# The first two pairs' preparation and 25 of 32 row-maximum tiles moved into the last half image of the q, k, v projection

## The chip, the cores and the metric

One core of one Trainium2 chip. The metric is the device time of one execution in microseconds (us); a kernel's number is the median of its runs.

## What is computed

A residual attention block over eight images of 32 x 32 tokens and 768 channels, with a relative position bias, 12 heads of 64:

```python
qkv = group_norm(x) @ qkv_w.T + qkv_b          # q, k, v: (8, 12, 1024, 64)
rel_h_attn = einsum('bnhwc,hkc->bnhwk', q5, rel_h)
rel_w_attn = einsum('bnhwc,wkc->bnhwk', q5, rel_w)
scores = einsum('bnqd,bnkd->bnqk', q, k) * scale + bias(rel_h_attn, rel_w_attn)
out = softmax(scores) @ v
return x + out @ proj_w.T + proj_b
```

## The kernel before, in words

The kernel has three stages. `project_qkv` makes q, k and v and stores them in DRAM; `attend` walks over 48 pairs of heads (six per image); `project_out` projects and adds x. Every engine runs its own written-out order of instructions and waits on semaphores.

**The projection to q, k, v** goes by half images of 512 tokens, 16 in all. A half image is 20 groups of 18 matmuls: 12 groups of q and k (`QK`, L347, 128x512) and then 8 groups of v (`VG`, L357, 128x384). Values are split in a high and a low part, so each product takes three matmuls. Five PSUM banks rotate (`BANKS`): a group waits for the eviction of the group five before it. ScalarE evicts the high part (L206) or v (L214), VectorE the low part (L305), and SyncE's queue (SP) stores them from four slots. The stage has a `Block` of its own: all engines leave it together, after the last stores have landed. Its weights fill the SBUF that attention's buffers take afterwards.

**Attention** needs, per pair, a preparation: TensorE multiplies q by the position tables in four chunks (`offsets`, L1051 and L1052, into `aux`), ScalarE copies them out (`copy_offs`, L715 and L717), VectorE takes the low part (`h_low`, L875). SP stores them to DRAM and reads them back shifted (`store_h`, `store_w`, `shift_h`, `load_w`, `load_h_high`). ScalarE and VectorE then build the operands (`copy_q_max` L749, `w_high` L757, `w_low` L885, `copy_k`, `copy_q`, `copy_k_crossed`, and constant rows of one-hots). From these operands comes the row maximum: 32 tiles of 128x512 per pair, each one matmul and one VectorE reduction. After the 32nd tile the maximum is reduced (L915), transposed (L1079), negated (L920) and spread by a small DMA (`load_max_rows`, L585). Only then can `local_scores` (L1093) open the first scores.

In the steady state the maximum of pair n+1 is computed among the scores of pair n (L1073, L909). For the first pair there is nothing to hide behind: its 32 tiles (L1165, reduced by L950 two tiles at a time) and the preparation of pairs 0 and 1 stand alone between the two stages.

Of the kernel before, what the change touches and what calls it, by code (L numbers as in the profile page):

```python
# [58 lines left out]
def project_qkv(nc, x_t, w_t, bias_cols, group_mean, qk_hi, qk_lo, v_rows):  # L59
# [7 lines left out]
    with ExitStack() as ctx:  # L67
        sb = lambda name, shape, dt: ctx.enter_context(nc.sbuf_tensor(name, shape, dt))
        sem = lambda name: ctx.enter_context(nc.semaphore(name))
        w_hi = sb("w_hi", [P, CB, 3 * C], F32R)  # L70
        w_lo = sb("w_lo", [P, CB, 3 * C], F32R)
        x_hi = sb("x_hi", [P, 2, CB, HALF], F32R)
        x_lo = sb("x_lo", [P, 2, CB, HALF], F32R)
        x_raw = sb("x_raw", [P, CB, T], F32)
# [38 lines left out]
        block = ctx.enter_context(nc.Block())  # L113
# [5 lines left out]
        def kv_part(tensor, c):  # L119

            n = 1 + c // CB
            return tensor[:, c % CB, n * C:(n + 1) * C]
# [4 lines left out]
        @block.sync  # L127
        def _(sp):
# [8 lines left out]
            def load_kv(c):  # L137
                if c >= 2:
                    sp.wait_ge(kv_lo_done, c - 1)
                sp.dma_start(kv_stages[c % 2], kv_part(w_rows, c)).then_inc(wkv_in[c % 2], 16)  # L140
# [7 lines left out]
            def image(i, last):  # L148
                for h in range(2):
                    n = 2 * i + h  # L150
                    for g in range(QK):
# [7 lines left out]
                        if first and g + 2 < 2 * CB:  # L159
                            load_kv(g + 2)  # L160
                        if h == 0 and g == (9 if first else 1) and not last:
                            sp.wait_ge(x_lo_done, 2 * i + 2)
                            sp.dma_start(x_raw[:, :, :], x_t[i + 1].rearrange("(p k) t -> p k t", k=CB)).then_inc(x_in, 16)
                    for g in range(VG):
# [3 lines left out]
                        sp.dma_start(dst, out_v[:, g % SLOTS, :].rearrange("p (j d) -> p j d", d=P)).then_inc(v_stored[g % SLOTS], 16)  # L168
            image(0, False)
# [3 lines left out]
            for s in range(SLOTS):  # L173
                sp.wait_ge(qk_stored[s], 32 * 2 * B * QK // SLOTS)
                sp.wait_ge(v_stored[s], 16 * 2 * B * VG // SLOTS)

        @block.scalar
        def _(act):
# [14 lines left out]
            def image(i, last):  # L193
                split_hi(2 * i + 1, 1)
                for h in range(2):
# [3 lines left out]
                    for g in range(QK):  # L199
# [3 lines left out]
                        if positive(32 * (n * (QK // SLOTS) + g // SLOTS)):  # L203
# [3 lines left out]
                                             bias=bias[:, g:g + 1]).then_inc(hi_out, 1)  # L207
                    for g in range(VG):
                        if g == (7 if isinstance(n, int) and n == 0 else 5) and h == 0 and not last:
                            deviation(i + 1)  # L210
                        if positive(16 * (n * (VG // SLOTS) + g // SLOTS)):
# [3 lines left out]
                                             ACT.Identity).then_inc(v_out, 1)  # L215
            for c in range(3):
                if c == 2:
                    deviation(0)
                act.wait_ge(wq_in[c], 16)
                nc.scalar.activation(q_part(w_hi, c), q_stages[c], ACT.Identity).then_inc(w_hi_done, 1)  # L220
# [6 lines left out]
        @block.gpsimd  # L227
        def _(pool):

            for c in range(3):  # L230
                pool.wait_ge(w_hi_done, c + 1)
                nc.gpsimd.tensor_tensor(q_part(w_lo, c), q_stages[c], words(q_part(w_hi, c)), ALU.subtract).then_inc(q_lo_done, 1)

        @block.vector
        def _(dve):
# [53 lines left out]
            def image(i, last):  # L289
                normalise(2 * i + 1, 1, i)  # L290
                for h in range(2):
# [3 lines left out]
                    for g in range(QK):  # L295
# [6 lines left out]
                        if h == 0 and g == 11 and not first and not last:  # L302
# [3 lines left out]
                                                       out_hi[:, s, :], ALU.add, ALU.subtract).then_inc(lo_out, 1)  # L306
                    if isinstance(n, int) and n == 0:
# [3 lines left out]
                    if h == 0 and not last:  # L311
                        reciprocal_deviation(i + 1)
            statistics(0)
# [8 lines left out]
        @block.tensor  # L322
        def _(pe):
# [4 lines left out]
            def image(i, last):  # L328
                for h in range(2):
                    n = 2 * i + h  # L330
                    pe.wait_ge(x_lo_done, n + 1)
                    for g in range(NG):
# [8 lines left out]
                        if g < QK:  # L341
                            out = ps[:, g % BANKS, :]
                            cols = slice(g * P, (g + 1) * P)
                            for k in range(CB):
                                a = [(w_hi, x_hi), (w_hi, x_lo), (w_lo, x_hi)]
# [3 lines left out]
                        else:  # L349
# [3 lines left out]
                            cols = slice(2 * C + c * VN, 2 * C + (c + 1) * VN)  # L353
                            for k in range(CB):
                                a = [(x_hi, w_hi), (x_hi, w_lo), (x_lo, w_hi)]
# [16 lines left out]
            image(B - 1, True)  # L372


def attend(nc, qk_hi, qk_lo, v_pairs, rel_tables, one_hots, local_hots, identity, h_scratch, h_shifted, w_scratch, den_scratch,
           rec_scratch, o_pairs, proj_w_t, shared, out_first, sems, attended):
# [16 lines left out]
    with ExitStack() as ctx:  # L393
# [5 lines left out]
        q_pair = [sb(f"q_pair{i}", [P, 2, T], F32R) for i in range(2)]  # L399
        rows = [[sb(f"{name}{i}", [P, 2, T], F32R) for name in ("k_crossed", "q_biased", "k_biased", "q_local")]  # L400
                + ([sb("q_pair2", [P, 2, T], F32R)] if i == 0 else []) for i in range(2)]
# [1080 lines left out]
```

## Time and profile before

| what | us |
|---|---|
| median of 3 runs | 3925.83 (3925.71 to 3927.69) |
| the profiled execution's own time | 3925.18 |
| its span, first to last instruction | 3923.4 |
| end of the last matmul of `project_qkv` | 1223.4 |
| start of the first `local_scores` | 1295.9 |

The last two are times from the span's start. A row of the timeline gives start and duration of one instruction or of several merged ones; in brackets stands how long the engine had been idle and what released it.

### The profile page before, as it was taken

To read this page: it belongs to the slowest core of one execution; us is meant where nothing else is said; L and a number is where in the kernel's file an instruction comes from. 1 tells how busy PE (TensorE), PEld (TensorE's weight loads), DVE (VectorE), ACT (ScalarE), POOL (GpSimd) and SP (SyncE) were. 2 spreads that over 40 slices of the span, in tenths; PEclk is the share of its full clock that TensorE was granted. 3 is DMA by queue.
4 is the path that set the end of the run, shared out by engine and by line. 5 is a ranking of instruction groups with operands and counts; after the bars stand their busy time and mean duration, and the time that the engine had idled before them with its cause. 6 is when DMAs were issued, how large, how long until landed. Compare 5 with 4: busy or idle time off the path is not lost.

```text
span 3923.4 us, 48309 instructions
## 1 busy us (share of the span) xinstructions
PE 3828.3 (98%) x17552; PEld 2549.3 (65%) x17552; DVE 2014.7 (51%) x2704; ACT 2043.5 (52%) x2004; POOL 1665.0 (42%) x675
## 2 busy tenths in 40 slices
PE   6999999999995999999999999999999999999999
PEld 5888888988984455555555555555555555548887
DVE  5222222122111766677666666676676666663332
ACT  3211211211213577777777777777777777751111
POOL 1000000000000477777777777777777777750000
PEclk9999999999997899999999999999999999999999
DMA  6243243234235677667776776677776776645554
GB/s 208 98 144 142 92 150 141 94 144 144 96 110 139 132 155 154 152 151 158 153 159 157 158 153 150 152 156 157 157 162 151 155 153 153 149 131 176 191 191 158
DMA packets 508713, 581.14 MB, mean 148 GB/s; under 512 B 290237, under 2 KB 342845, under 8 KB 502777
## 3 DMA queue, kind: packets, MB, share of 16 engines
q1 hardware_dynamic: 487104, 553.05, 54.6%
q10 hardware_dynamic: 21432, 25.81, 2.6%
q8 instruction: 102, 1.67, 0.2%
q14 instruction: 75, 0.61, 0.1%
HBM read 312.15 MB, written 277.59 MB: 150 GB/s over the span
## 4 chain that ended last, share of the span: by engine, by line
PE 63%; ACT 3%; DVE 1%; issue 1%; DMA 1%; SPq 0%; ACTq 0%; POOL 0%; DVEq 0%; POOLq 0%
PE ps_s L1111 18%; PE ps_o L1125 16%; PE aux L1073 11%; PE ps_y L1267 10%; PE ps_s L1093 4%; PE aux L1051 1%; ACT offs L717 1%; ACT prob L817 1%; PE aux L1144 1%; PE aux L1052 1%; PE aux L1079 0%; DVE half_max L950 0%; DVE prob_sum L896 0%; PE ps_s L1165 0%; DMA q_pair<-q_lo_d 0%
## 5 line engine op out<-in xcount | busy, mean ns | idle before, releaser
L699 POOL TENSOR_TENSOR prob_sum<-prob_sum,prob 128x1024 f32<-128x1024 f32 x570 | 1425.6, 2527 | 138.9 <-ACT prob L817 138.6
L909 DVE TENSOR_REDUCE half_max<-aux 128x1 f32<-128x512 f32 x1504 | 1028.9, 687 | 506.6 <-PE aux L1073 503.9
L817 ACT ACTIVATE prob<-ps_s 128x1024 f32<-128x1024 f32 x768 | 782.0, 1025 | 427.5 <-PE ps_s L1111 422.3
L1125 PE MATMUL ps_o<-prob,v 128*64 128x512 f32 x3072 | 743.6, 605 | 0.0
L1073 PE MATMUL aux<-shared 128*128 128x512 f32 x1504 | 640.6, 426 | 3.4 <-DVE half_max L909 2.2
L680 POOL MEMSET offs<- 128x128 f32 x1 | 0.2, 205 | 1197.5 <-POOLq L67 1197.5
L1111 PE MATMUL ps_s<-q_pair,k_crossed 128*128 128x512 f32 x1536 | 486.1, 397 | 0.0
L1111 PE MATMUL ps_s<-q_biased,k_biased 128*128 128x512 f32 x1536 | 480.4, 393 | 0.0
L347 PE MATMUL ps_qkv<-x_hi,w_hi 128*128 128x512 f32 x1152 | 449.9, 391 | 9.2 <-issue 9.2
L347 PE MATMUL ps_qkv<-x_hi,w_lo 128*128 128x512 f32 x1152 | 449.3, 390 | 0.0
L347 PE MATMUL ps_qkv<-x_lo,w_hi 128*128 128x512 f32 x1152 | 449.2, 390 | 0.0
L1073 PEld LDWEIGHTS aux<-shared 128*128 128x128 f32 x1504 | 281.5, 187 | 247.1 <-issue 165.4
L696 POOL TENSOR_TENSOR prob_sum<-prob 128x1024 f32<-128x1024 f32 x95 | 229.9, 2441 | 494.9 <-PE aux L1144 412.8
L206 ACT ACTIVATE out_slots<-ps_qkv,bias 128x512 fp32r<-128x512 f32 x192 | 132.1, 688 | 570.7 <-PE ps_qkv L347 570.6
L1125 PEld LDWEIGHTS ps_o<-prob,v 128*64 128x64 f32 x3072 | 186.2, 136 | 357.2 <-issue 334.7
L305 DVE SCALAR_TENSOR_TENSOR out_slots<-ps_qkv,bias,out_slots 128x512 fp32r<-128x512 f32 x192 | 142.9, 747 | 494.4 <-ACT out_slots L206 494.4
L1267 PE MATMUL ps_y<-o_hi,shared 128*128 128x512 f32 x1152 | 359.5, 393 | 4.4 <-DVE o_lo L1277 4.4
L1111 PEld LDWEIGHTS ps_s<-q_biased,k_biased 128*128 128x128 f32 x1536 | 288.8, 188 | 58.6
L1111 PEld LDWEIGHTS ps_s<-q_pair,k_crossed 128*128 128x128 f32 x1536 | 285.0, 188 | 59.0 <-issue 13.9
L357 PE MATMUL ps_qkv<-w_hi,x_hi 128*128 128x384 f32 x768 | 257.4, 335 | 0.9 <-DVE w_lo L242 0.9
L357 PE MATMUL ps_qkv<-w_hi,x_lo 128*128 128x384 f32 x768 | 256.8, 334 | 0.0
L357 PE MATMUL ps_qkv<-w_lo,x_hi 128*128 128x384 f32 x768 | 256.7, 334 | 0.0
(89 smaller groups left out, 4299.9 us busy)
## 6 DMA issues: line engine op xcount, KB each, us to landing
q_hi_d<-out_slots SPq DMA_DIRECT2D x96, 256.0 KB, 2.1
q_lo_d<-out_slots SPq DMA_DIRECT2D x96, 256.0 KB, 2.3
k_hi_d<-out_slots SPq DMA_DIRECT2D x96, 256.0 KB, 2.1
k_lo_d<-out_slots SPq DMA_DIRECT2D x96, 256.0 KB, 2.3
v_d<-out_slots SPq DMA_DIRECT2D x128, 192.0 KB, 2.1
q_pair<-q_hi_d SPq DMA_DIRECT2D x48, 512.0 KB, 5.0
q_pair<-q_lo_d SPq DMA_DIRECT2D x48, 512.0 KB, 6.8
shared<-k_hi_d SPq DMA_DIRECT2D x48, 512.0 KB, 11.3
```

Source lines behind the costliest of these rows:

```text
L305: nc.vector.scalar_tensor_tensor(out_lo[:, s, :].bitcast(F32R), ps[:, g % BANKS, :], bias[:, g:g + 1], out_hi[:, s, :], ALU.add, ALU.subtr ...
L347: last_mm = nc.tensor.matmul(out, w[:, k, cols], x[:, h, k, :], start=(k == 0 and j == 0), stop=(k == CB - 1 and j == 2))
L357: last_mm = nc.tensor.matmul(out, x[:, h, k, toks], w[:, k, cols], start=(k == 0 and j == 0), stop=(k == CB - 1 and j == 2))
L696: nc.gpsimd.tensor_tensor(prob_sum[:, e, :], prob[:, e, 0, :], prob[:, e, 1, :], ALU.add).then_inc(sums[e], 1)
L699: nc.gpsimd.tensor_tensor(prob_sum[:, e, :], prob_sum[:, e, :], prob[:, e, kb % SLOTS, :], ALU.add).then_inc(sums[e], 1)
L817: nc.scalar.activation(prob[:, e, kb % SLOTS, :], ps_s[:, e, :], ACT.Exp).then_inc(exp_done, 1)
L909: nc.vector.reduce_max(half_max[:, t:t + 1], aux[:, BANK[t] * HALF:(BANK[t] + 1) * HALF], AX_X).then_inc(max_done, 1)
L1073: mm = nc.tensor.matmul(aux[:, bank], q_max[s][:, e, qb * P:(qb + 1) * P], k_max[s][:, e, half * HALF:(half + 1) * HALF], start=True, stop ...
L1093: nc.tensor.matmul(ps_s[:, g // 2, g % 2 * HALF:(g % 2 + 1) * HALF], k_local[rows, keys], q_local[s][rows, NVAR - 1 - kb // 2, :], start=T ...
L1111: mm = nc.tensor.matmul(ps_s[:, e, cols], k[:, e, keys], q[:, e, cols], start=False, stop=(j == 1))
L1125: mm = nc.tensor.matmul(ps_o[own[e], cols], v[s][:, kb, own[e]], prob[:, e, kb % SLOTS, cols], start=(kb == 0), stop=(kb == KB - 1))
L1267: mm = nc.tensor.matmul(ps[:, g, :], w[:, k, cols], o[h][:, k, :], start=(k == 0 and j == 0), stop=(k == CB - 1 and j == 2))
```

## The change

The two stages now share one `Block`. `project_qkv` returns its engine functions instead of running them, and in its last half image (`last and h == 1`) calls `early.scalar`, `early.vector`, `early.sync` and `early.tensor` after or within its groups. Each of these performs one step of attention's preparation, chosen by the group's number `g`. `wait_for` waits until a named part of the projection is over, since SBUF is laid out anew so that the early buffers lie over parts of the projection's that are dead sooner. `aux` moves to banks of its own.

On TensorE the `offsets` chunks of pair 0 stand ahead of groups 2 to 5 and those of pair 1 ahead of groups 9 to 12; 25 row-maximum tiles stand in the last five v groups, one ahead of each k of 1 to 5. The tiles are now reduced one at a time (`first_max`), from `aux`. The 16 `one_hots` rows for k are read once into `raw` and copied by ScalarE after the projection, and `y` of `project_out` lies elsewhere and waits once for the last `o` store.

```diff
+                                if last and h == 1:
+                                    early.tensor(pe, g, k)
...
+        CHUNKS_AT = (2, 9)
+        EARLY_TILES, PER_GROUP_EARLY = QK + 3, 5
+        EARLY_DONE = (QK + VG - EARLY_TILES) * PER_GROUP_EARLY
...
+                if g == QK:
+                    wait_for(sp, "w_qk")
+                    load_max_operands(0, 0)
+                    load_hots()
+                    load_h_high(0, 0)
+                if g == QK + 1:
+                    store_h(1, 1, 0)
+                    load_crossed(0, 0)
...
+                if g in (QK, QK + 2):
+                    s = (g - QK) // 2
+                    dve.wait_ge(hots_in, 16 * 4)
+                    for e in range(2):
+                        nc.vector.tensor_copy(k_max[s][own[1], e, :], raw[own[1], :]).then_inc(max_hots, 1)
+                if g == QK + 1:
+                    wait_for(dve, "w_qk")
+                    for e in range(2):
+                        for half in range(2):
+                            w_low(0, 0, e, half)
+                if g >= EARLY_TILES:
+                    for t in range((g - EARLY_TILES) * PER_GROUP_EARLY, (g - EARLY_TILES + 1) * PER_GROUP_EARLY):
+                        first_max(t)
...
+            def first_tile(t):
+
+                e, qb, half = t // (2 * KB), t // 2 % KB, t % 2
+                if t == 0:
+                    pe.wait_ge(offs_out, 16)
+                    pe.wait_ge(h_lo_out, 8)
+                    pe.wait_ge(max_hots, 2)
+                    pe.wait_ge(max_in, MAX_IN)
+                    pe.wait_ge(q_max_copied, 1)
+                    pe.wait_ge(w_hi_done, 2)
+                if t >= 2:
+                    pe.wait_ge(max_done, t - 1)
+                nc.tensor.matmul(aux[:, half * HALF:(half + 1) * HALF], q_max[0][:, e, qb * P:(qb + 1) * P],
+                                 k_max[0][:, e, half * HALF:(half + 1) * HALF], start=True, stop=True).then_inc(tile_done, 1)
...
+            for t in range(EARLY_DONE, TILES):
+                first_tile(t)
+            pe.wait_ge(ident_in, 16)
             transpose_max(0)
             pe.wait_ge(max_done, TILES)
+            wait_for(pe, "evicted")
+            pe.wait_ge(k_local_done, 1)
             local_scores(0, 0, 0)
```

TensorE's order in the fourth v group of the last half image (g = `QK` + 3), now; the products with L385 are those that were L357, and `shared` holds `q_max` and `k_max`:

```order
L385 MATMUL ps_qkv<-w_hi_v,x_hi 128x384 [waits lo_out]
L385 MATMUL ps_qkv<-w_lo_v,x_hi 128x384
L385 MATMUL ps_qkv<-w_hi_v,x_lo 128x384
L1253 MATMUL aux<-shared 128x512 [waits max_in,q_max_copied,max_hots,w_hi_done2,h_lo_out,offs_out]
L385 MATMUL ps_qkv<-w_hi_v,x_hi 128x384
L385 MATMUL ps_qkv<-w_lo_v,x_hi 128x384
L385 MATMUL ps_qkv<-w_hi_v,x_lo 128x384
L1253 MATMUL aux<-shared 128x512
L385 MATMUL ps_qkv<-w_hi_v,x_hi 128x384
L385 MATMUL ps_qkv<-w_lo_v,x_hi 128x384
L385 MATMUL ps_qkv<-w_hi_v,x_lo 128x384
L1253 MATMUL aux<-shared 128x512 [waits max_done]
```

Before, such a group was 18 products in a row; now tile 0 with its six waits stands three matmuls into it, and the third tile waits for VectorE's first reduction.

VectorE's order before, from the last evictions of the projection to the first reductions:

```order
L305 SCALAR_TENSOR_TENSOR out_slots<-ps_qkv,bias,out_slots 128x512 [waits hi_out] x24
L67 UNCONDITIONAL_BRANCH
L1431 UNCONDITIONAL_BRANCH [waits barrier_Pool_Activation_PE_DVE_SP_release]
L866 TENSOR_TENSOR table_lo<-offs,table_hi 128x128 [waits table_hi_done]
L875 TENSOR_TENSOR offs_low<-aux,offs 64x512 [waits offs_out] x4
L939 CAST k_local<-o 128x256 [waits consts_in]
L942 CAST k_biased<-rec 64x1024 x4
```

The same engine now, from the eviction of the last k group on:

```order
L325 SCALAR_TENSOR_TENSOR out_slots<-ps_qkv,bias,out_slots 128x512 [waits hi_out]
L947 TENSOR_TENSOR offs_low<-aux,offs 64x512 [waits h_stored1,offs_out]
L947 TENSOR_TENSOR offs_low<-aux,offs 64x512 [waits offs_out]
L1030 CAST shared<-raw 64x1024 [waits hots_in]
L1030 CAST shared<-raw 64x1024
L957 TENSOR_TENSOR q_biased<-offs_low,shared 32x512 [waits w_hi_done2,group_done]
L957 TENSOR_TENSOR q_biased<-offs_low,shared 32x512
L957 TENSOR_TENSOR q_biased<-offs_low,shared 32x512 [waits w_hi_done2]
L957 TENSOR_TENSOR q_biased<-offs_low,shared 32x512
L1030 CAST shared<-raw 64x1024 [waits hots_in]
L1030 CAST shared<-raw 64x1024
L1011 TENSOR_REDUCE half_max<-aux 128x1 [waits tile_done] x32
```

The barrier between the stages is gone, and eight casts and subtractions stand between the last `h_low` and the first reduction.

SyncE's queue now, during the first three v groups (`out_slots` to `v_d` are the projection's own stores):

```order
L186 DMA v_d<-out_slots 128x3x128 [waits v_out]
L594 DMA shared<-k_hi_d 64x2x1024 [waits group_done]
L642 DMA raw<-one_hots 32x1024 x4
L599 DMA shared<-h_shifted_d 32x2x1024 [waits h_shifted]
L186 DMA v_d<-out_slots 128x3x128 [waits v_out]
L578 DMA h_d<-offs 64x1024 [waits offs_out]
L580 DMA h_d<-offs_low 64x1024 [waits h_lo_out]
L566 DMA k_crossed<-k_lo_d 64x2x1024
```

What attention loads for tile 0 (`k_hi_d`, the one-hots, `h_shifted_d`) is queued behind the store of the first v group.

## Rows read from the trace of the kernel before

**Rows 1.** The page: span, and TensorE's busy time
```profile
span 3923.4 us, 48309 instructions
PE 3828.3 (98%) x17552; PEld 2549.3 (65%) x17552; DVE 2014.7 (51%) x2704; ACT 2043.5 (52%) x2004; POOL 1665.0 (42%) x675
```

**Rows 2.** Windows of 1 us: us, engines busy, granted clock, DMA share, GB/s
```profile
1223.00:1224.00 1.00, 0.37 (x3) 0.05 (x1) 0.00 (x0) 0.49 (x1) 0.00 (x0) 1.00 0.00 0
1228.00:1229.00 1.00, 0.00 (x0) 0.00 (x0) 0.00 (x0) 0.00 (x0) 0.00 (x0) 0.65 0.19 32
...
1303.00:1304.00 1.00, 1.00 (x5) 0.81 (x4) 0.69 (x1) 0.77 (x1) 0.00 (x0) 0.80 1.07 233
...
3518.00:3519.00 1.00, 0.00 (x0) 0.00 (x0) 1.00 (x2) 0.00 (x0) 0.00 (x0) 0.82 0.00 0
3525.00:3526.00 1.00, 1.00 (x5) 0.74 (x5) 0.00 (x0) 0.00 (x0) 0.00 (x0) 0.77 0.97 360
```

**Rows 3.** Timeline of TensorE: offsets, first local scores, first product of `project_out`
```profile
1236.99 0.76 PE L1051 MATMUL aux<-q_pair,table_hi 128*128 128x512 f32 x1 [13.63 <-DMA q_pair<-q_lo_d]
...
1267.99 0.76 PE L1051 MATMUL aux<-q_pair,table_hi 128*128 128x512 f32 x1 [18.60 <-ACT offs L717]
...
1295.88 0.80 PE L1093 MATMUL ps_s<-q_local,k_local 17*128 17x512 f32 x4 [2.25 <-DMA q_local<-mx_t]
...
3519.42 0.76 PE L1267 MATMUL ps_y<-o_hi,shared 128*128 128x512 f32 x1 [4.38 <-DVE o_lo L1277]
```

**Rows 4.** Timeline of ScalarE: evictions in the projection, copies of the preparation
```profile
1190.32 0.69 ACT L206 ACTIVATE out_slots<-ps_qkv,bias 128x512 fp32r<-128x512 f32 x1 [3.39 <-PE ps_qkv L347]
1194.40 0.69 ACT L206 ACTIVATE out_slots<-ps_qkv,bias 128x512 fp32r<-128x512 f32 x1 [3.39 <-PE ps_qkv L347]
...
1201.62 0.49 ACT L214 ACTIVATE out_slots<-ps_qkv 128x384 f32<-128x384 f32 x1 [2.45 <-PE ps_qkv L357]
1204.74 0.49 ACT L214 ACTIVATE out_slots<-ps_qkv 128x384 f32<-128x384 f32 x1 [2.63 <-PE ps_qkv L357]
...
1238.29 0.59 ACT L715 ACTIVATE offs<-aux 64x512 fp32r<-64x512 f32 x1 [7.34 <-PE aux L1052]
1238.90 1.02 ACT L717 ACTIVATE offs<-aux 64x512 f32<-64x512 f32 x1
...
1248.87 1.91 ACT L749 ACTIVATE shared<-q_pair 64x2048 fp32r<-64x2048 f32 x1
1256.80 3.77 ACT L757 ACTIVATE shared<-offs_low 32x1024 fp32r<-32x1024 f32 x2 [6.02 <-DMA offs_low<-w_d]
```

**Rows 5.** Timeline of VectorE: casts, `w_low`, the last reductions, steady reductions
```profile
1244.83 2.51 DVE L942 CAST k_biased<-rec 64x1024 fp32r<-64x1024 f32 x4
1258.76 3.81 DVE L885 TENSOR_TENSOR q_biased<-offs_low,shared 32x512 fp32r<-32x512 f32 x4 [11.43 <-ACT shared L757]
...
1290.38 2.37 DVE L950 TENSOR_REDUCE half_max<-ps_s 128x2 f32<-128x1024 f32 x2 [0.23 <-PE ps_s L1165]
...
1332.11 3.46 DVE L909 TENSOR_REDUCE half_max<-aux 128x1 f32<-128x512 f32 x5 [2.04 <-PE aux L1073]
```

**Rows 6.** A window of 20 us between the stages, columns as in Rows 2
```profile
1240.00:1260.00 20.00, 4.46 (x8) 2.15 (x8) 6.00 (x10) 13.81 (x13) 0.00 (x0) 0.50 0.95 215
```

**Rows 7.** DMA issues between 1220 and 1345 us: KB each, median us to landing
```profile
v_d<-out_slots SPq DMA_DIRECT2D x2, 192.0 KB, 2.1
shared<-h_shifted_d SPq DMA_DIRECT2D x3, 256.0 KB, 4.3
v<-v_d SPq DMA_DIRECT2D x2, 512.0 KB, 10.1
```

**Rows 8.** Timeline of SyncE's queue: the four small loads of the row maximum
```profile
1293.97 2.45 SPq L585 DMA_DIRECT2D q_local<-mx_t  x4
```

**Rows 9.** The end of attention: the last `o` store, and `y`'s fifth block
```profile
3536.35 0.36 SPq L589 DMA_DIRECT2D o_d<-o  x1
3545.18 0.75 DVE L1357 SCALAR_TENSOR_TENSOR y<-ps_y,out_biases,x_res 128x512 f32<-128x512 f32 x1 [2.24 <-PE ps_y L1267]
```

More of the change, by code:

```diff
@@ L56, in words, with project_qkv @@
     return ap.bitcast(F32)
[L59 removed]
+class Early:
+    pass
+def project_qkv(nc, x_t, w_t, bias_cols, group_mean, qk_hi, qk_lo, v_rows, sems, early, ends):
     QK = 2 * CB
@@ L160, in image @@
                             load_kv(g + 2)
+                        if last and h == 0 and g == 3:
+                            early.load(sp)
+                        if last and h == 1:
+                            early.sync(sp, g)
                         if h == 0 and g == (9 if first else 1) and not last:
@@ L172, in _, with scalar @@
             image(B - 1, True)
[L173 to L178, printed above, removed]
+            for sem, count in ends["all"]:
+                sp.wait_ge(sem, count)
+        def scalar(act):
             act.sem_inc(v_out, VG)
@@ L312, in image @@
                         reciprocal_deviation(i + 1)
+                    if last and h == 1:
+                        for g in range(VG):
+                            early.vector(dve, QK + g)
             statistics(0)
@@ L630, in sync @@
+            if stage == "load":
+                return load_first()
+            if stage is not None:
+                return step_ahead(stage)
+            load_v(0, 0)
             load_max_rows(0, 0)
@@ L953, in vector @@
+            if stage is not None:
+                return step_ahead(stage)
+            for t in range(EARLY_DONE, TILES):
+                first_max(t)
+            dve.wait_ge(memsets, 2)
             negate_max(0)
+            wait_for(dve, "all")
             for t in range(AHEAD):
@@ new lines, in step_ahead @@
+            def step_ahead(g, k):
+                for n, at in enumerate(CHUNKS_AT):
+                    if k == 0 and at <= g < at + 4:
+                        if n == 0 and g == at:
+                            pe.wait_ge(tables_done, 1)
+                        offsets(n, g - at, n)
+                if g >= EARLY_TILES and k > 0:
+                    first_tile((g - EARLY_TILES) * PER_GROUP_EARLY + k - 1)
+            if stage is not None:
+                return step_ahead(*stage)
+            for t in range(EARLY_DONE, TILES):
+                first_tile(t)
```

321 lines of the change are left out of this document (176 added, 145 removed).

## The prediction, made before the changed kernel ran

> **What bounds the kernel now.** I read the page's busy times first, then the windows around the border of the first two stages, then the timelines of the engines there. TensorE is busy for 98% of the span [rows 1], so the kernel is bound by it nearly everywhere, and the only large gap that the change can touch is the one between the projection and the first pair. Its last projection matmul ends at 1223.37 (the window from 1223 shows 0.37 us of work) [rows 2]. It then waits 13.63 us for the first pair's q, later 18.60 us for copies behind ScalarE's operand building, and opens the first local scores at 1295.88 [rows 3]. The gap is thus 72.51 us, filled with 16 offset matmuls, 32 tiles and waiting. In it the clock is at half (0.50 of 2.4 GHz) [rows 6]; it returns at about 1303.4 (0.80 over the window from 1303) [rows 2].
>
> The units of the sum: a qk group takes 1194.40 - 1190.32 = 4.08 us, 0.227 us for each of its 18 matmuls of 512 columns; a v group takes 1204.74 - 1201.62 = 3.12 us, 0.173 us per matmul of 384 columns [rows 4]. Eight v groups are 24.96 us, so the last half image's v groups began at T = 1223.37 - 24.96 = 1198.41, and the local scores came at T + 97.5.
>
> **The change, part by part.**
>
> *Added to TensorE's busy stream.* 16 offset matmuls and 25 tiles, all of 512 columns, at the full clock's 0.227 us: 3.6 + 5.7 = 9.3 us. Seven of the eight offset chunks stand ahead of T (7 x 0.454 = 3.2 us), one behind it.
>
> *Costed at nothing in the qk groups.* A chunk gives ScalarE 0.59 + 1.02 us beside an eviction of 0.69 [rows 4]: 2.3 us, inside the group's 4.08. VectorE's eviction and `h_low` are shorter still, five banks give slack, and the loads of q (two pairs, 2 MB) have the rest of the image before. The cover is about 1.8 us a group; without it each chunk would show its 1.6 us, 13 us for eight.
>
> *The wait of tile 0.* Now count from the moment T' at which the v groups begin. TensorE reaches tile 0 after the chunk, three groups and three matmuls: 0.45 + 9.36 + 0.52 = T' + 10.3. What it waits for starts with SP's store of v group 0, which is evicted at about T' + 0.45 + 3.12 + 0.1 + 0.49 = 4.2. Behind that store SP issues k (512 KB), four one-hot loads (512 KB) and the shifted rows (256 KB), at some 0.5 us an issue, to T' + 7.7. With the store that is 1.47 MB. The busy window moved 215 GB/s [rows 6], so 6.8 us of transfer from about T' + 5.3, plus a delay of about 1: the last lands at T' + 13.1. From its issue the row's 4.3 us [rows 7] would give T' + 12.0, and a queue as in that window no more than T' + 15. I take 13.3. ScalarE's chain (copy of the chunk 1.6, `copy_q_max` 1.91, eviction 0.49, `w_high` 3.77 [rows 4], from 4.2) ends at T' + 12.0, just ahead. VectorE's two casts of the one-hots, 0.63 us each [rows 5], follow the one-hots' landing at about 12 and end with the rest. TensorE stands 3.0 us.
>
> *The wait of tile 2.* Tiles 0 and 1 need no reduction. The third tile needs the first, and on VectorE that stands behind `w_low`, 3.81 us, and two more casts, 1.26 us [rows 5]: 13.3 + 3.81 + 1.26 + 0.69 = T' + 19.1. TensorE is there at 13.3 + 1.5 = 14.8. It stands another 4.3 us. Evictions of v are ScalarE's, so nobody else waits for VectorE.
>
> *Afterwards the tiles fit.* A tile comes every 0.52 + 0.23 = 0.75 us, a reduction takes 3.46 / 5 = 0.69 [rows 5]. ScalarE has 0.49 plus 1.9 to 3.8 us of copies per group of 4.25 us, with banks to spare. SP has some 7.3 MB of stores and loads in these groups, 34 us at 215 GB/s against about 38 us, so its queue is nearly full but catches up while tile 0 waits.
>
> *The end of the stage:* 24.96 + 0.45 + 5.68 + 3.0 + 4.3 = T' + 38.4.
>
> *The clock.* Whether the stand of 4.3 us lowers it is the open cost. Twice the trace shows TensorE idle and the clock falling: after 1223.37, in the window from 1228, and within an idle time of 4.38 us before 3519.42, at about 3518.6 [rows 2, 3]. The first spares the change, the second does not, and it is much the nearest in length, with 3.0 us of standing shortly before in our case. After 3519.42 the work ran at half until about 3525.5 (0.77 over that window) [rows 2]: 6 us in which half the work is done, a loss of 3 us. The price is between 0 and 4 us (the return after 1295.88 took 7.5); I take 3. The Trainium skill, "TensorE: Matmul & The Clock Gate", section "HAM oscillation — how this bites in real kernels", says that gaps in which TensorE waits inside a stream of matmuls bring the clock down again and again. By that rule the sum is the one with 3 us; by the first of the two rows alone it would be without.
>
> *The rest of the maximum.* Seven tiles remain, at VectorE's pace: 0.45 + 7 x 0.69 = 5.3 us. From the last reduction's end (1290.38 + 2.37 = 1292.75 [rows 5]) to the local scores before were 3.13 us [rows 3], of them 2 from the issue of the small load at 1293.97 [rows 8]. That load now follows `load_v`, 512 KB whose issue waits until all stores have landed: eviction, 0.4 of issue and 2.1 us [rows 7] put it at about T' + 41.9, and at 215 GB/s it lasts 2.4 us plus its delay. The small load is issued at T' + 43.7 + 1.2. The bounds are 0 and 5 us: at the row's 10.1 us to landing [rows 7] `load_v` lands 7 us after the small load's issue, which takes 2 anyway. I add 0.5, since 512 KB from T' + 41.9 are nearly through.
>
> *The sum.* Local scores at T + 3.2 + 38.4 + 3 + 5.3 + 3.1 + 0.5 = T + 53.5 instead of T + 97.5: 44.0 us less. The first pair then starts at half clock as before, so nothing follows. Moving `y` costs nothing: its fifth block is due at 3545.18, the last `o` store is issued at 3536.35 [rows 9], 8.8 us earlier. If it took longer than that, VectorE would show the excess.
>
> The profiled execution took 3925.18 us, its span being 3923.4 [rows 1]; 3925.18 - 44.0 = 3881.2. The median of the runs is 0.65 us above it: 3881.8.
>
> **The rivals.**
>
> *The clock holds.* Then 3 us come back, and if it also holds through the seven tiles, the first pair starts fast and saves about 2 more: 3876.8 to 3878.8. For it speaks that neither stand reaches the 5 us after 1223.37, against it the fall before 3519.42.
>
> *The queue is late.* SP issues in one order, and `load_w` of pair 1 is three steps behind `store_w`. If the transfers average 170 instead of 215 GB/s (pieces of 128 and 256 bytes in the shifts), 7.3 MB need 43 us. Tile 0 then waits about 2 us longer, ScalarE's second `w_high` holds the eviction of the last v group, and the local scores wait for that eviction and for a late `load_v`, 5 us more. Total 3887 to 3890. The Trainium skill, "DMA: Bandwidth & Descriptors", section "Queues, rings and completion order", says that on each of the 16 engines one issuer's descriptors are consumed in ring order. By that rule the small load stands behind whatever is left of `load_v`; the trace has no such pair between the stages, where the small load ran alone.
>
> *Slower than before: the clock does not come back.* The half clock between 1228 and 1303 covers work broken by waits [rows 2, 6]. If groups with tiles between them, each tied to VectorE, kept it down as that mixture did, all TensorE work up to its return would double. Work worth W us at full speed then costs W more. It decides from 47 us (the 44 gained and the 3 already charged): the 19 us left of the v groups and 28 us of the first pair. At 60 us the time is 3881.8 - 3 + 60 = 3939. Dense work brought the clock back within 8 us in both places [rows 2, 3], so I give it 1 in 100.
>
> *Without effect.* If something else released the local scores at the old time, nothing would change; the chain into them consists of the maximum's steps and the waits named, all of which move. 1 in 100.
>
> **How the numbers follow.** Forecast with its own errors of a few microseconds in landings, 3878.8 to 3885: 0.52. Clock holds: 0.24. Late queue: 0.22. The two others 0.02. The range 3875 to 3889 leaves out about 2 in 10. A measurement of this kernel tells about 0.2% (8 us) from no change. All main cases lie 37 us or more below, so faster 0.97, same 0.01, slower 0.02.
>
> **What would show it.** In the changed profile: TensorE idle about 3 us ahead of the first L1253, released by the load of the shifted rows or the one-hots; about 4.3 us ahead of the third, released by the first reduction; a granted clock at half for some 6 us after that; 25 tiles every 0.75 us; then seven every 0.69 us, and local scores about 44 us earlier than 1295.88. The forecast is wrong if tile 0 waits over 6 us, if the qk groups with chunks take longer than 4.55 us, or if something other than the small load releases the local scores.

## The result and the profile after

| | before | after |
|---|---|---|
| median of 4 runs each, us | 3925.77 (3925.21 to 3927.69) | 3880.38 (3878.93 to 3882.12) |
| the profiled execution's own time | 3925.18 | 3880.06 |
| first `local_scores` | 1295.88 | 1255.45 |
| first product of `project_out` | 3519.42 | 3478.29 |
| from there to the span's end | 403.98 | 400.01 |

The ratio is 0.9884, with an interval of 0.9871 to 0.9898: 45.4 us less, where 44.0 were forecast. The forecast median was 3881.8. The page of the changed kernel, the lines that answer to [rows 1] and the chain's shares by engine:

```profile
span 3878.3 us, 48324 instructions
PE 3814.5 (98%) x17552; PEld 2548.0 (66%) x17552; DVE 2019.3 (52%) x2720; ACT 2042.8 (53%) x2004; POOL 1664.8 (43%) x675
...
PE 94%; ACT 3%; DVE 1%; DMA 1%; issue 1%; POOL 0%; SPq 0%; ACTq 0%; DVEq 0%; POOLq 0%
```

The span is 45.1 us shorter, and the table above divides that: 40.4 us up to the local scores, 0.7 within attention, 4.0 in the output projection. The first is less than forecast, the last was not forecast at all.

TensorE's timeline of the changed kernel, at the places that answer to [rows 3]; a number in brackets is idle time ahead of the row:

```profile
1160.64 0.47 PE L1144 MATMUL aux<-q_pair,table_hi 128*128 128x512 f32 x1 [1.87 <-issue]
...
1205.22 0.40 PE L1144 MATMUL aux<-q_pair,table_hi 128*128 128x512 f32 x1
...
1219.33 0.47 PE L1253 MATMUL aux<-shared 128*128 128x512 f32 x1 [3.58 <-DVE shared L1030]
1219.64 0.34 PE L385 MATMUL ps_qkv<-w_hi_v,x_hi 128*128 128x384 f32 x1
...
1224.90 0.79 PE L1253 MATMUL aux<-shared 128*128 128x512 f32 x1 [3.65 <-DVE half_max L1011]
...
1247.33 0.92 PE L1253 MATMUL aux<-shared 128*128 128x512 f32 x2
...
1255.45 0.80 PE L1186 MATMUL ps_s<-q_local,k_local 17*128 17x512 f32 x4 [2.27 <-DMA q_local<-mx_t]
...
3478.29 0.76 PE L1375 MATMUL ps_y<-o_hi,shared 128*128 128x512 f32 x1 [4.48 <-DVE o_lo L1385]
```

The first row is a stand of 1.87 us that the prediction does not have. The second is the last chunk ahead of the v groups: T' is 1205.22, 6.8 us behind the old T. Then come the two stands that were forecast, ahead of tile 0 and of the third tile, and the local scores at T' + 50.2. The trace lists the first stand under "issue", that is, it names no releaser; VectorE's timeline around it does:

```profile
1159.59 0.75 DVE L325 SCALAR_TENSOR_TENSOR out_slots<-ps_qkv,bias,out_slots 128x512 fp32r<-128x512 f32 x1 [3.33 <-ACT out_slots L224]
1160.26 0.28 DVE L1016 TENSOR_TENSOR table_lo<-offs,table_hi 128x128 fp32r<-128x128 f32 x1
...
1217.83 1.29 DVE L1030 CAST shared<-raw 64x1024 fp32r<-64x1024 f32 x2 [7.06 <-DMA raw<-one_hots]
1219.04 3.88 DVE L957 TENSOR_TENSOR q_biased<-offs_low,shared 32x512 fp32r<-32x512 f32 x4
1222.85 1.27 DVE L1030 CAST shared<-raw 64x1024 fp32r<-64x1024 f32 x2
1224.15 1.29 DVE L1011 TENSOR_REDUCE half_max<-aux 128x1 f32<-128x512 f32 x2
...
1243.95 8.35 DVE L1011 TENSOR_REDUCE half_max<-aux 128x1 f32<-128x512 f32 x12 [0.59 <-PE aux L1253]
1252.40 0.18 DVE L987 TENSOR_REDUCE mx<-half_max 128x16 f32<-128x32 f32 x1
```

`table_lo` ends at 1160.54, 0.1 us ahead of the chunk that needs it, and it stands behind the projection's eviction, which ends at 1160.34. Its source `table_hi` stands behind an eviction too, on ScalarE (its timeline):

```profile
1158.87 0.69 ACT L224 ACTIVATE out_slots<-ps_qkv,bias 128x512 fp32r<-128x512 f32 x1 [3.39 <-PE ps_qkv L373]
1159.46 0.30 ACT L851 ACTIVATE table_hi<-offs 128x128 fp32r<-128x128 f32 x1
```

It ends at 1159.76, so VectorE's eviction accounts for the last half microsecond of the stand, and the place of `table_hi` for the rest. In VectorE's timeline, the rows from 1217.83 to 1224.15 are the queue that releases the third tile. The last 12 reductions run without a gap, to 1252.30.

The granted clock of the changed kernel around the stands, columns as in [rows 2]; the rows answer to [rows 6]:

```profile
1220.50:1221.00 0.50, 0.50 (x4) 0.28 (x2) 0.50 (x2) 0.26 (x1) 0.00 (x0) 0.80 1.12 221
1221.00:1221.50 0.50, 0.24 (x1) 0.00 (x0) 0.50 (x2) 0.00 (x0) 0.00 (x0) 0.50 0.92 173
...
1226.00:1228.00 2.00, 2.00 (x8) 1.90 (x7) 1.11 (x2) 0.00 (x0) 0.00 (x0) 0.50 1.00 122
...
1230.00:1232.00 2.00, 2.00 (x10) 1.86 (x9) 0.93 (x2) 1.80 (x2) 0.00 (x0) 0.74 0.39 105
```

0.80 over the half microsecond from 1220.5 is full clock up to 1220.8 and half after it. The stand ahead of the third tile begins only at 1221.25 (1224.90 - 3.65): the clock fell before it, behind the stand of 3.58 us ahead of tile 0. It returned at about 1231.0. From 1224.90 on TensorE worked through it: 6.1 us at half, 3.1 lost.

SyncE's queue, answering to [rows 8], and the landing of the load ahead of it (its last column, as in [rows 7]):

```profile
1250.45 0.36 SPq L573 DMA_DIRECT2D v<-v_d  x1
1253.52 2.44 SPq L620 DMA_DIRECT2D q_local<-mx_t  x4
```

```profile
v<-v_d SPq DMA_DIRECT2D x1, 512.0 KB, 3.5
```

`load_v` landed 3.5 us after its issue, at 1253.95, while the small loads were still being issued. The local scores stood 2.27 us; before it was 2.25 [rows 3].

### The profile page after: what moved, and what is told of

It reads as the page before. It is cut to its first block, busy times and chain, and to the rows that moved or that the text cites. A ratio compares the mean times of both kernels' runs of the same rounds, so it can differ in the third digit from the quotient of the medians.

```text
span 3878.3 us, 48324 instructions
## 1 busy us (share of the span) xinstructions
PE 3814.5 (98%) x17552; PEld 2548.0 (66%) x17552; DVE 2019.3 (52%) x2720; ACT 2042.8 (53%) x2004; POOL 1664.8 (43%) x675
## 4 chain that ended last, share of the span: by engine, by line
PE 94%; ACT 3%; DVE 1%; DMA 1%; issue 1%; POOL 0%; SPq 0%; ACTq 0%; DVEq 0%; POOLq 0%
PE ps_qkv L373 20%; PE ps_s L1204 18%; PE ps_o L1218 16%; PE aux L1166 11%; PE ps_qkv L385 10%; PE ps_y L1375 10%; PE ps_s L1186 4%; PE aux L1144 1%; ACT prob L892 1%; ACT offs L771 1%; PE aux L1237 1%; PE aux L1145 1%; PE aux L1172 0%; DMA x_raw<-x_t 0%; DMA out_slots<-qkv_w_t 0%
## 5 line engine op out<-in xcount | busy, mean ns | idle before, releaser
L373 PE MATMUL ps_qkv<-x_hi,w_hi_qk 128*128 128x512 f32 x1152 | 449.9, 391 | 10.1 <-issue 9.2
L373 PE MATMUL ps_qkv<-x_hi,w_lo_qk 128*128 128x512 f32 x1152 | 449.3, 390 | 0.0
L373 PE MATMUL ps_qkv<-x_lo,w_hi_qk 128*128 128x512 f32 x1152 | 449.2, 390 | 0.0
L385 PE MATMUL ps_qkv<-w_hi_v,x_hi 128*128 128x384 f32 x768 | 258.4, 337 | 1.2 <-DVE w_lo_v L262 1.2
L385 PE MATMUL ps_qkv<-w_hi_v,x_lo 128*128 128x384 f32 x768 | 257.7, 336 | 0.0
L385 PE MATMUL ps_qkv<-w_lo_v,x_hi 128*128 128x384 f32 x768 | 257.7, 336 | 0.0
```

What stands on the lines that cost most here:

```text
L373: last_mm = nc.tensor.matmul(out, w[:, k, cols], x[:, h, k, :], start=(k == 0 and j == 0), stop=(k == CB - 1 and j == 2))
L385: last_mm = nc.tensor.matmul(out, x[:, h, k, toks], w[:, k, cols], start=(k == 0 and j == 0), stop=(k == CB - 1 and j == 2))
```

## The experiments

Times stand against runs of the kernel before on the same chip (3925.5 to 3927.2 us in the four groups of runs). Of each kernel one execution was profiled.

**x1: the preparation alone.** How much of the gain do the 25 early tiles bring?

```diff
-        EARLY_TILES, PER_GROUP_EARLY = QK + 3, 5
+        EARLY_TILES, PER_GROUP_EARLY = QK + VG, 5
```

> The changed kernel with all 32 tiles of the first pair behind the projection; only the preparation stays early. Theory A (the early tiles pay for themselves only just): without them the two stands of 3.6 and 3.7 us and the half clock (3.1 us) go, and 5.7 us of matmuls leave the v groups, while 25 reductions of 0.69 us (17.3 us) come back behind them; local scores about 51 us after the v groups begin instead of 50.2, so +1 us against the changed kernel, about 3881.5, and still some 44 us faster than before. Theory B (the early tiles carry a large part of the gain): 17.3 - 5.7 = 11.6 us slower than the changed kernel, about 3892.

3883.6 us (3881.72 to 3886.12), 43.2 less than before, against 45.4 for the whole change, as theory A had it. The ratios to before, 0.9887 [0.9872, 0.9902] and 0.9884 [0.9871, 0.9898], can't be told apart; theory B, 3892, lies outside them. All 32 tiles now follow the v groups, at VectorE's pace (its timeline):

```profile
1232.41 5.15 DVE L1011 TENSOR_REDUCE half_max<-aux 128x1 f32<-128x512 f32 x8 [7.25 <-PE aux L1253]
...
1239.41 1.31 DVE L1011 TENSOR_REDUCE half_max<-aux 128x1 f32<-128x512 f32 x2 [0.27 <-PE aux L1253]
1240.99 1.30 DVE L1011 TENSOR_REDUCE half_max<-aux 128x1 f32<-128x512 f32 x2 [0.27 <-PE aux L1253]
```

The rows start 1.58 us apart for two tiles: 0.79 each, and not 0.65, since the clock fell at about 1237 in such light work (0.50 from 1238) and each pair of reductions then waits 0.27 us for a matmul. The local scores came at T' + 53.1, against T' + 50.2: the early tiles are worth 2.9 us, since they lengthen the v groups from 25.6 to 42.3 us, by matmuls, stands and half clock, and shorten the rest of the maximum behind them from 24.4 to 4.8. Nearly all of the gain is there without them. It is not the preparation's alone: x1 also keeps the joint block of the two stages, which no run separates from it, and the new places in SBUF, which are worth 4 us (x4 below).

**x2: `w_low` between the first reductions.** VectorE now casts only the first slot's one-hots ahead of tile 0, does one `w_low` after each of tiles 1, 3, 5 and 7, and casts the second slot after the maximum.

```diff
+        LOW_AFTER = (1, 3, 5, 7)
...
+                if t in LOW_AFTER:
+                    w_low(0, 0, LOW_AFTER.index(t) // 2, LOW_AFTER.index(t) % 2)
...
+                if g == QK:
+                    copy_hots(0)
                     wait_for(dve, "w_qk")
-                    for e in range(2):
-                        for half in range(2):
-                            w_low(0, 0, e, half)
...
             negate_max(0)
+            copy_hots(1)
```

> The changed kernel, but VectorE's four w_low pieces stand singly behind tiles 1, 3, 5 and 7 instead of ahead of tile 0, and its second pair of one-hot casts behind the maximum. Theory A (the stand ahead of the third tile is VectorE's queue, and the clock falls because the two stands come together): the stand of 3.65 us goes, the clock stays at 2.4 GHz (3.1 us), and VectorE's 10 reductions and 4 subtractions (10.8 us) over two groups of 4.3 us cost 1 to 2 us again: 5 to 6 us faster than the changed kernel, about 3875. Theory B (the first stand of 3.6 us alone lowers the clock): only 2 to 2.5 us faster, about 3878. Theory C (something else released the third tile): same time.

3876.75 us (3874.31 to 3877.22), 50.1 less than before. On VectorE two reductions and one `w_low` alternate (its timeline); below it TensorE's tile 0:

```profile
1220.53 1.37 DVE L1017 TENSOR_REDUCE half_max<-aux 128x1 f32<-128x512 f32 x2 [0.78 <-PE aux L1255]
1221.94 1.07 DVE L958 TENSOR_TENSOR q_biased<-offs_low,shared 32x512 fp32r<-32x512 f32 x1
1223.04 1.29 DVE L1017 TENSOR_REDUCE half_max<-aux 128x1 f32<-128x512 f32 x2
```

```profile
1219.96 0.47 PE L1255 MATMUL aux<-shared 128*128 128x512 f32 x1 [3.42 <-DVE shared L1012]
```

The stand of 3.65 us is gone (five small ones hold 1.8 us), so it was the order on VectorE. The clock, over 1220 to 1246, stays at 1.00, and the local scores came at T' + 45.7 instead of T' + 50.2. Of these 4.5 us the half clock is some 3, and that part is not shown to be the order's. In the changed kernel the clock had fallen before the stand of the third tile began, behind tile 0's 3.58 us; here tile 0 stands too, for 3.42 us, and the clock holds. So neither theory has it right: the two stands together did not lower the clock, and a stand of this length alone does not always do so. In the runs x2 (0.9869 [0.9854, 0.9884]) can't be told from the changed kernel. The same trace shows the stand for `table_lo` at its worst (windows of TensorE's clock just behind it):

```profile
1160.00:1162.00 2.00, 2.00 (x6) 1.53 (x7) 0.00 (x0) 0.00 (x0) 0.00 (x0) 0.53 0.73 270
1162.00:1164.00 2.00, 2.00 (x7) 1.64 (x6) 0.00 (x0) 0.00 (x0) 0.00 (x0) 0.62 0.01 4
```

The same 1.87 us lowered the clock here, and in x1, but not in the changed kernel and not in x6 (1.00 in each such window). It costs about 1.6 us more.

**x3: the chunks one group later.** Then `table_lo` has a group's time.

```diff
-        CHUNKS_AT = (2, 9)
+        CHUNKS_AT = (3, 9)
```

> The changed kernel with the first pair's four offset chunks one group later (CHUNKS_AT = (3, 9)). Theory A (TensorE's 1.87 us of idle time ahead of the first chunk is the wait for table_lo, which VectorE makes only after its eviction of the group before): the idle time goes and the kernel is 1.9 us faster, about 3878.5. Theory B (the idle time has another cause, such as issue): it moves along with the chunk, no difference.

3878.7 us (3876.85 to 3879.07), 48.1 less than before. No stand at the first chunk: ScalarE's evictions come 4.09 and 4.61 us apart around it. So the stand was the wait for `table_lo`. The local scores came 3.8 us earlier than in the changed kernel, and the output projection 1.5 us earlier (in between the clock fell once more, from 1273.7 to 1277.1); the ratio to before, 0.9875 [0.986, 0.989], can't be told from that of the changed kernel. Tile 0 stood a little longer, and the clock fell inside that stand, at 1215.6 (TensorE's timeline and a window):

```profile
1216.90 0.77 PE L1253 MATMUL aux<-shared 128*128 128x512 f32 x1 [3.74 <-DVE shared L1030]
```

```profile
1214.00:1216.00 2.00, 0.00 (x0) 0.00 (x0) 0.61 (x1) 1.38 (x2) 0.00 (x0) 0.91 1.03 252
```

T' is 1202.62, 2.60 us earlier than in the changed kernel: mostly the 1.87 us and 0.5 that ScalarE's evictions already were ahead before any chunk (1158.34 against 1158.87). The one-hots landed 2.44 us earlier and tile 0 started 2.43 us earlier, since their chain begins with a store behind T': what is won ahead of T' is not lost in that wait. The other 1.2 us are the clock's. It fell 5 us earlier, was half for a good part while TensorE waited for VectorE anyway, and was back at 1225.9, 3.4 us into the work behind the third tile's stand instead of 6.1.

**x4: the kernel before, with its tensors moved.** The change also allocates `biases`, seven small tensors and `raw` elsewhere. Does that alone give the 4 us in the output projection?

```diff
+        biases = sb("out_biases", [P, 2 * CB], F32)
+        smalls = [...]
+        shared = sb("shared", [P, 2 * CB * C], F32R)
+        raw = sb("raw", [P, T], F32)
```

> The kernel before with nothing but addresses changed: the small constants and raw of attention lie ahead of and behind shared, as in the changed kernel, so all that project_out uses lies some KB further; order of instructions and waits as before. Theory A (the last stage is 3.6 us shorter in the changed kernel because of where its tiles lie): half images of project_out take 24.43 us instead of 24.68, the time is 3.6 us less, about 3922. Theory B (the place of y, or chance, does it): 24.68 us and 3925.8 as before.

3922.26 us (3919.43 to 3923.66), ratio 0.9987 [0.9978, 0.9996] to before; the local scores came at 1296.90 as before, and the output projection took 399.8 us instead of 403.98. So it does: of the 45.4 us of the change some 41 are left for the rest of it.

**x6: only the last three v groups carry tiles**, 15 early and 17 late.

```diff
-        EARLY_TILES, PER_GROUP_EARLY = QK + 3, 5
+        EARLY_TILES, PER_GROUP_EARLY = QK + 5, 5
```

> The changed kernel with the early tiles in the last three v groups alone (15 instead of 25 early, 17 behind the projection), VectorE's order kept. Theory A (time is set by VectorE's 32 reductions from the moment its operands are there; early tiles on TensorE help only as far as VectorE can follow): TensorE reaches tile 0 at 16.7 us after the v groups begin, when its operands have long landed, and the third tile about when VectorE gets there, so one stand of 1 to 2 us instead of 3.6 and 3.7, no half clock in the v groups, and 10 more reductions behind (7 us at 0.69, 8 at the half clock's 0.79): local scores 46 to 48 us after the v groups begin instead of 50.2, 2 to 4 us faster than the changed kernel. Theory B (every tile moved out of the v groups costs its reduction): 10 x (0.69 - 0.25) = 4.5 us slower.

3876.35 us (3875.78 to 3877.34), 49.1 less than before. Tile 0 doesn't stand any more; the stands in these groups are 2.2 us together. The local scores came at T' + 46.4, 3.8 us sooner than with 25 early tiles, as theory A had it. Gone are 3.1 us of half clock and 5 us of stands, added are ten more late reductions. In the runs, with 0.9876 [0.9861, 0.9891], x6 can't be told from the changed kernel:

```profile
1214.00:1240.00 26.00, 23.45 (x115) 19.91 (x113) 21.50 (x31) 16.46 (x15) 0.00 (x0) 1.00 0.98 236
1240.00:1242.00 2.00, 1.77 (x4) 0.73 (x3) 1.77 (x4) 1.94 (x2) 0.00 (x0) 0.68 0.31 98
```

These windows show full clock throughout the v groups, and its fall only in the light work of the late tiles.

**x8 and x5: the mends together.** x8 has the edits of x2 and x3, and the one-hots issued ahead of `load_max_operands`; x5 is x8 with 20 early tiles (`QK + 4`).

```diff
-                    load_max_operands(0, 0)
                     load_hots()
+                    load_max_operands(0, 0)
                     load_h_high(0, 0)
...
-        EARLY_TILES, PER_GROUP_EARLY = QK + 3, 5
+        EARLY_TILES, PER_GROUP_EARLY = QK + 4, 5
```

> The changed kernel with three repairs together: the first pair's chunks one group later, w_low between the tiles, and the one-hots loaded ahead of k; still 25 early tiles from the fourth v group. The repairs remove different waits, so their gains add if the theory of each holds: 2 to 3.5 us for the chunks, 4.5 us for w_low, and up to 1 us for the one-hots; about 8 us faster than the changed kernel, or 53 less than before. If one wait only takes the place of the other, less than 6 us.

> As x8_all_four with the early tiles one v group later (20 early, 12 behind the projection). Theory A (VectorE's reductions are the bound): the stand of 3.4 us ahead of tile 0 disappears from TensorE and five reductions move behind the projection, which is a draw within 1.5 us of x8_all_four. Theory B (TensorE's stands are what costs): 3 us faster than x8_all_four.

x8: 3872.02 us, the median of three runs (3869.95 to 3875.01; a fourth took 8246.82 us and is left out). x5: 3872.57 (3870.12 to 3873.3), ratio 0.9864 [0.9849, 0.9879]. Against before they take 53.5 and 52.9 us less, the changed kernel 45.4. x8 and x5 can't be told apart, which was theory A of x5. The interval of the changed kernel, 0.9871 to 0.9898, overlaps theirs ([0.9847, 0.9883] for x8) at the edge: that the mends add to about 8 us is likely, not certain. Yet in x8 tile 0 still stands and the clock falls for it (0.74 over the half microsecond from 1215.0), and in x5 neither happens (TensorE's timelines, x8 and then x5):

```profile
1215.77 0.76 PE L1255 MATMUL aux<-shared 128*128 128x512 f32 x1 [3.07 <-DMA shared<-h_shifted_d]
```

```profile
1216.78 0.47 PE L1255 MATMUL aux<-shared 128*128 128x512 f32 x1 [0.30 <-DMA shared<-h_shifted_d]
```

The local scores came at 1248.35 and 1248.05. When TensorE's waits no longer decide, VectorE's 32 reductions and four `w_low`, one after the other from the landing of the shifted rows, do: 32 x 0.69 + 4 x 1.08 = 26.4 us of the 27.5 between the first reduction's start at 1217.35 in x5 and the end of the last, and of 28.7 us in x8. That bound is the same in both kernels.

**x7, x9 to x12: which address.** Five variants of the kernel before. x7, x11 and x12 only make the bias tile longer, by 16, 464 and 176 bytes, to move what lies behind it:

```diff
-        biases = ctx.enter_context(nc.sbuf_tensor("out_biases", [P, 2 * CB], F32))
+        biases = ctx.enter_context(nc.sbuf_tensor("out_biases", [P, 2 * CB + 116], F32))
```

x9 is x4 with `shared` first again; x10 moves `shared` behind the small tensors and pads behind it.

```diff
+        shared = sb("shared", [P, 2 * CB * C], F32R)
         biases = sb("out_biases", [P, 2 * CB], F32)
         smalls = [...]
-        shared = sb("shared", [P, 2 * CB * C], F32R)
```

```diff
         smalls = [...]
         shared = sb("shared", [P, 2 * CB * C], F32R)
+        pad = sb("pad", [P, 84], F32)
```

> The kernel before with four unused columns (16 bytes) behind the bias columns, so that q_pair and every later tile, among them o_hi and o_lo of project_out, start 16 bytes further on a multiple of 64 bytes, while the weights stay where they were. Theory A (the last stage is slower before because the moving operand starts 48 bytes past a multiple of 64): half images of project_out take 24.44 us instead of 24.68 and the time is about 4 us less. Theory B (the large move of addresses or of the weights did it): 24.68 us, and no difference.

> The kernel before with the same small tensors and raw allocated early as in the previous layout experiment, but behind the projection's weights (shared) instead of ahead of them: shared stays at byte 0 of each partition, while the output projection's own tensors (o_hi, o_lo, o_raw, x_res, y) move by 7,856 bytes to byte 44768, where they lie in the changed kernel. Nothing else is changed. Theory A, the address of the output projection's moving operands or results sets the pace: half images come every 24.44 us, and the whole takes 3922 us. Theory B, the address of the weights does: half images stay at 24.67 us and the whole at 3925.5 to 3926.5 us. The first pair's local scores start at about 1297 us of the span by both.

> The kernel before with the biases and the small tensors ahead of the weights (shared), which so lie at byte 3808 as in the changed kernel, and a pad of 336 bytes behind them, so that the output projection's own tensors move by 4,096 bytes and keep their place within 4 KB. Nothing else is changed. Theory A, the address of the output projection's moving operands or results sets the pace: half images stay at 24.67 us and the whole at 3925.5 to 3926.5 us. Theory B, the address of the weights does: 24.44 us, and 3922 us. If both this kernel and its partner give 24.44 us, or neither does, it takes more than one of the addresses.

> The kernel before with its bias tile 464 bytes longer: the weights stay at byte 0, the output projection's own tensors lie at byte 37376, a multiple of 512 bytes behind the weights, as in the changed kernel (3808 and 44768). So far distances that leave 0 on division by 512 gave half images of 24.44 us, 48 and 64 gave 24.68 us, 224 and 336 gave 25.17 us. Theory A, the distance between the weights and the moving operands, taken within 512 bytes, sets the pace: 24.44 us here, and 3922 us in all. Theory B, the earlier numbers fall into this pattern by chance, or it goes by a coarser one (this distance leaves 512 on division by 4096): 24.68 or 25.17 us, and 3925.5 or 3935 us.

> The kernel before with its bias tile 176 bytes longer: the weights stay at byte 0, the output projection's own tensors lie at byte 37088, which leaves 224 on division by 512. Theory A, the distance within 512 bytes sets the pace: half images of 25.17 us as where it was 224 before, and 3932 to 3936 us in all. Theory B, something else in the two slower kernels did it: 24.68 us, and 3925.5 to 3926.5 us.

The addresses that the expectations name don't all hold. In the built programs every tensor starts at a multiple of 32 bytes, and the bias tile has 48, so 16 bytes behind it lie unused. x7 fills just these: nothing moves, and it is the kernel before once more. The table has the addresses of the built programs, counted from the lowest one of attention; "operands" is the first of the output projection's tensors, and the others keep its remainder.

| kernel | weights at byte | operands at byte | distance mod 512 | half image, us | output projection, us | median, us |
|---|---|---|---|---|---|---|
| before | 0 | 36928 | 64 | 24.68 | 403.98 | 3925.5 to 3927.2 |
| x7 | 0 | 36928 | 64 | 24.67 | 403.8 | 3925.52 |
| x4 | 3776 | 44736 | 0 | 24.44 | 399.8 | 3922.26 |
| after | 3776 | 44736 | 0 | 24.43 | 400.01 | 3880.38 |
| x11 | 0 | 37376 | 0 | 24.41 | 398.94 | 3923.48 |
| x9 | 0 | 44736 | 192 | 25.16 | 410.37 | 3935.31 |
| x12 | 0 | 37088 | 224 | 25.13 | 410.17 | 3936.59 |
| x10 | 3776 | 40992 | 352 | 25.17 | 411.3 | 3936.64 |

The half image is the distance of ScalarE's `o_hi` copies over the last 12 halves, the output projection the time from its first product to the span's end. x9 and x10 fell out as neither of their two theories had it: both were slower than before. The place of the operands alone doesn't decide (x4 and x9 have the same, 24.44 and 25.16), nor that of the weights alone (x11 and x12 have the same, 24.41 and 25.13). That left the distance between the two sides, and x11 and x12 were made to test it; both gave the half image expected. That 512 is the period is not shown: x4 and x11, at 0 and 512 on division by 4096, are equally fast, but remainders on 256 (0, 64, 192, 224, 96) order the eight kernels as well. The same window of 260 us of before, of x11 and of x12, one fence each; TensorE works through all of it at full clock, and the first x counts its instructions:

```profile
3600.00:3860.00 260.00, 260.00 (x1138) 213.33 (x1137) 87.36 (x127) 41.71 (x66) 0.00 (x0) 1.00 0.55 195
```

```profile
3600.00:3860.00 260.00, 260.00 (x1149) 215.29 (x1148) 89.78 (x130) 41.73 (x66) 0.00 (x0) 1.00 0.56 197
```

```profile
3600.00:3860.00 260.00, 260.00 (x1116) 209.36 (x1115) 83.73 (x121) 37.92 (x60) 0.00 (x0) 1.00 0.52 185
```

1138, 1149 and 1116 matmuls: 0.228, 0.226 and 0.233 us each.

## Why the prediction came out as it did

The mechanism was right in the main, and so was the direction, and the median lies 1.4 us from the forecast. But the sum was right by luck, because missed terms cancelled: 3.5 us lost before the local scores, 4.0 us gained in the output projection. The change by itself is worth some 41 us, 3 less than forecast.

- *Chunks in the qk groups, 3.2 us:* 6.8 in fact. "Costed at nothing" failed at its first step: it weighed ScalarE's and VectorE's time per group, but not the order at the first chunk, where `table_hi` and then `table_lo` wait in line behind evictions: 1.87 us. Seven chunks cost 0.53 us each (evictions 4.61 instead of 4.08 us apart), not 0.454: 0.5 more, and over the 4.55 us a group that the prediction had named as a sign of being wrong. The other 1.2 us were there long before, at the projection's start: the same eviction starts at 151.39 and 152.58 in the two traces. It lies between 151.4 and 152.7 in all profiled kernels, so this is no effect that could be told from scatter.
- *The wait of tile 0, 3.0 us:* 3.58. The one-hots landed at T' + 12.6, not 12, and as both casts take 1.29 us they, and not the shifted rows, released the tile, at T' + 14.1 instead of 13.3.
- *The wait of the third tile, 4.3 us:* 3.65, at T' + 19.7 instead of 19.1; the error of tile 0 runs through. x2 shows that it was the order on VectorE.
- *The clock, 3 us:* 3.1 in size, but not by the step that the prediction priced. It asked whether the stand of the third tile would lower the clock; the clock fell at 1220.8, 0.45 us before that stand began, behind tile 0's stand, to which the prediction gave no price of its own. The size came out because the half clock lasted 6.1 us into the work all the same. The Trainium skill, "TensorE: Matmul & The Clock Gate", section "HAM oscillation — how this bites in real kernels", says that gaps inside a stream of matmuls bring the clock down, and the trace agrees (1.00 before 1220.5, 0.50 from 1221.0). But which stand does it is not a matter of its length alone: 3.42 us in x2 did not, 3.07 in x8 did.
- *Tiles afterwards:* 0.76 us apart, as forecast; the v groups ended at T' + 42.3, forecast 41.4 with the clock.
- *The rest of the maximum:* 4.8 instead of 5.3 us, and 3.15 for the chain, as before. So the 3.5 us are 3.6 of the chunks and 0.9 of the v groups, less 0.5 here and 0.5 of the next line.
- *`load_v` ahead of the small load, 0.5 us:* nothing. It landed at 1253.95, before the last of the small loads was issued, and the local scores stood 2.27 us, before 2.25. What the rule cited from "DMA: Bandwidth & Descriptors", section "Queues, rings and completion order", of the Trainium skill would do when much of a transfer is left in the ring was thus not put to the test.
- *`y`:* its fifth block started at 3503.72, 8.7 us after the issue of the last `o` store at 3494.99, without a wait for it, as it had been [rows 9].
- *What the prediction left out altogether:* that the change moves tensors, and that this has a price. x4 gives its size, 4 us, x11 and x12 its cause as far as it is known.
- *The gap before:* the prediction calls the clock half throughout between 1228 and 1303. It was full from 1272.7 to 1276.1 (1.00 over 1273 to 1276). Only the rival of the clock that does not come back leans on it, and that did not occur.

Of the rivals, "the clock holds" is what x2 and x5 show for the v groups, and it comes with more than the 3 us of the clock because a stand goes too; what decides whether it holds is open. "The queue is late" did not come: the one-hots landed 0.6 us late, not 2, and the last eviction of v was on time.

Left open: why distances of 192 to 352 bytes modulo 512 cost 10 to 12 us in the output projection against those of 0, which of its tensors matters (all keep the same remainder), and why x10 and x12 also lose 3.5 us within attention (2227.0 and 2227.1 us from the local scores to the output projection, against 2223.5 before). The eight kernels of the table spread there from 2222.8 to 2227.1 us, those at distance 0 from 2222.8 to 2225.2, and one trace each can't tell this from scatter.

## What to carry to other kernels

When work is moved into a stream that was dense, walk each moved instruction's inputs through the order of the engine that makes them, for the first one above all: two of the three stands here were a short operation in line behind other work of its engine, and both went away with a change of order or place that cost nothing (x2, x3). Taking work early pays only until the next engine is full: in the traces 25 early tiles brought the local scores 2.9 us forward against none (x1), 15 brought them 3.8 us further (x6), and once the order was mended 20 and 25 were equal (x5, x8). A gain that holds a change of the clock is not the edit's until a run shows why the clock changed. And a change that allocates anything should be compared with the old kernel in the new layout, or its effect and the layout's are read as one. So should an address that one means to move: x7 moved nothing.

## What the runs showed of the hardware

- The pace of the output projection's fp32 matmuls at full clock went with the distance in SBUF between the weights and the stage's other tensors: 24.4 us per half image at multiples of 512 bytes (x4, after, x11), 24.7 at 64 beyond one, 25.1 to 25.2 at 192, 224 and 352; 1149, 1138 and 1116 matmuls in 260 us.
- A stand of 1.87 us lowered the clock in two kernels (x1, x2) and left it in two (after, x6); one of 3.42 us (x2) left it, those of 3.07 (x8), 3.58 (after) and 3.74 us (x3) lowered it. Work without a long stand lowered it too: in x1 it fell some 5 us into the tiles at VectorE's pace, which have waits of a fraction of a microsecond, and stayed at 0.50 to their end.
- 512 KB from DRAM landed in 3.5 us when all stores ahead of them had landed, against 10.1 in the busy stretch [rows 7].
